# Contiguous expert lists, an early choice of the two best experts, and the last normalisation beside the last expert, in a one-core attention and mixture-of-experts kernel

## The chip, the core and the metric

The kernel runs on 1 core of one Trainium2 chip. The metric is the device time of the program in microseconds (us). Beside it stand the span of a profiled execution, which is the stretch from its first to its last recorded instruction, and the mean clock that the throttle granted to TensorE. Engines carry the profile's names: PE (TensorE matmul), PEld (its weight loads), DVE (VectorE), ACT (ScalarE), POOL (GpSimd), SP (SyncE), and a q behind a name is that engine's instruction queue.

## What is computed

A state-space attention with residual and layer norm, then a mixture of experts with residual and layer norm, over 8 x 1024 tokens of 256 features in fp32. The part that the change touches is the second half:

```python
probs = softmax(x @ router_w.T)                   # 8192 tokens, 8 experts
topw, topi = top_k(probs, 2); topw = topw / (topw.sum(-1) + 1e-06)
order = lexsort((-fw, fe))                        # per expert, by falling weight
keep = rank < capacity                            # capacity 1280
g = einsum('ecd,edf->ecf', disp, wg); u = einsum('ecd,edf->ecf', disp, wu)
eo = einsum('ecf,efd->ecd', silu(g) * u, wd)      # D = 256, F = 1024
out = zeros.at[st].add(gathered * (sw * keep))
x = layernorm(x + out)
```

`_layernorm` is (x - mean) / sqrt(var + 1e-5), without gain or offset.

## The kernel before

The program is a chain of blocks, each with its own instruction stream per engine, and engines meet at a block's end. In order: `attention` (to 1759.8 us of the span), `route` (L844, to 1836.9), `experts` (L1138, to 2656.9) and `last_norm` (L1552, to the end). Engines meet by semaphores only; the order of each engine's work is written out by hand.

**Attention** runs 16 chunks of 512 tokens in 64 slots each as pipelined stages; the last stage only closes chunk 15. The router's logits (`logits`, 64 tiles of 128 tokens by 8 experts) come out of each chunk's end. DVE sums the last rows at L567, then has nothing left in the block.

**Route** chooses the two best experts of every token on DVE in one dependent chain over all 64 tiles (L1024 to L1060: row maximum, exponential on ACT, two rounds of maximum and first-wins mask, weights), and lays the weights as `fw`, which PE turns. Ahead of the chain's second step DVE waits for all 15 tables and constants that POOL makes (L1027). Then 15 steps search each expert's capacity threshold by quarters: DVE counts against three limits (L1077), PE sums, DVE sets `found` and `limit` (L1101). In twelve of them DVE also masks a piece of expert 0's weights (L1091), and ACT (L979) and POOL (L952) split it in a high and a low part.

**Experts.** For each expert a list of its 1280 tokens is made by PE from one-hot tables that DVE builds (`prepare`: `hot_high` L1279, `values` L1289, `hot_low` L1294): 64 matmuls (L1468) with a stationary `hot_low` of 128x128 bf16 and 50 moving columns of `values`. Both were laid with the tile last, so that the stationary operand steps by 8 elements (16 bytes) and the moving one by 64. The list of expert e+1 is made in steps 5, 6, 8 and 10 of expert e's 24 steps, two eighths at a time (`PREPARE_AT`, `LIST_AT`). A step is one of 8 slices of F for one of three token chunks (4, 3, 3 tiles of 128): gate and up products (L1501), silu on ACT, product, mask and low part on DVE (L1355, L1363, L1340), high part on ACT (L1405), and three steps later the down product (L1518). ACT evicts each chunk scaled by the token's share (L1417); POOL adds its tiles to the accumulator in DRAM by indirect DMAs (L1243), and gathers the next expert's tokens (L1233).

**Last norm.** When the last scatter has landed, a block of its own reads all 8192 rows in 16 groups of 4 tiles, takes moments on DVE (L1603, L1614, L1621, L1623), the root on POOL (L1639, L1643), normalises 3 tiles on ACT (L1651) and 1 on POOL (L1634) of each group, and stores.

Of the kernel before, what the change touches and what calls it, by code (L numbers as in the profile page):

```python
# [6 lines left out]
F32 = mybir.dt.float32  # L7
F32R = mybir.dt.float32r
BF16 = mybir.dt.bfloat16
# [46 lines left out]
SLOTS = NST * DT  # L56
SEED_AT, ACC_READ_AT = (7, 10), (7, 8)
# [12 lines left out]
class Stage:  # L70

    def __init__(self, c, parity, main, front, raw, close):
        self.c, self.parity, self.other = c, parity, 1 - parity
        self.main, self.front, self.raw, self.close = main, front, raw, close
        self.fills = [n for n in FILL_AT if n in FRONT and front or n in RAW and raw or n in CLOSE and close]
# [72 lines left out]
def attention(nc, a, dram, logits, ident):  # L148

    with ExitStack() as ctx:  # L150
# [95 lines left out]
        x1_stored = sem("x1_stored")  # L246
        N_STAGED, N_WEIGHTS = 2, 8
# [75 lines left out]
        def _(pool):  # L323
# [4 lines left out]
            pool.wait_ge(consts_set, 4)  # L328
# [64 lines left out]
        def _(act):  # L393
# [65 lines left out]
            def chunk(s):  # L459
                c, parity, other = s.c, s.parity, s.other  # L460
                for slot in range(SLOTS):
# [20 lines left out]
                    for name in s.fills:  # L482
                        if READ_AT.get(name) == slot:
                            read_fill(s, name)
                    if slot == EARLY_AT and s.main:
# [51 lines left out]
        def _(dve):  # L537
# [43 lines left out]

            def chunk(s):
# [34 lines left out]
            over_chunks(dve, chunk)  # L617

# [167 lines left out]

def weight_buffers(nc, ctx):
# [13 lines left out]
    part = [sb(f"w_part{i}", [P, PIECES * PIECE], F32R) for i in range(2)]  # L801

# [3 lines left out]
    def down(t):  # L806
# [6 lines left out]
        "mask": [sb(f"w_mask{i}", [P, PIECE], I32) for i in range(3)],  # L813
# [29 lines left out]

def route(nc, a, k, w, logits, ident):  # L844

    with ExitStack() as ctx:
# [6 lines left out]
        full3 = [P, TILES, NE]  # L853
        row_max = sb("row_max", [P, TILES, 1])
        shifted = sb("shifted", full3)
        probs = sb("probs", full3)
        row_sum = sb("row_sum", [P, TILES, 1])
        top = [sb(f"top{i}", [P, TILES, 1]) for i in range(2)]
        mask = [sb(f"mask{i}", full3) for i in range(2)]
        equal = sb("equal", full3)  # L860
        key = sb("key", full3)
        key_max = sb("key_max", [P, TILES, 1])
        rest = sb("rest", full3)
        weight = [sb(f"weight{i}", [P, TILES, 1]) for i in range(2)]
        first_wins = sb("first_wins", [P, 1, NE])
# [10 lines left out]
        fw = sb("fw", [P, TG, NE, TI])  # L876
# [38 lines left out]
        TABLES = 15  # L915
# [11 lines left out]
        def _(pool):  # L927
            exact = {"allow_small_or_imprecise_dtypes": True}
            nc.gpsimd.iota(first_wins[:], [[-1, NE]], NE, 0, **exact).then_inc(made, 1)
            nc.gpsimd.iota(distance[:], [[-TI, NE], [0, TI]], 0, 1).then_inc(made, 1)  # L930
            nc.gpsimd.iota(order[:], [[1, P]], P, -1).then_inc(made, 1)
            nc.gpsimd.memset(ones[:], 1.0).then_inc(made, 1)
            nc.gpsimd.memset(half_width[:, 0:2], 0.0).then_inc(made, 1)
            nc.gpsimd.memset(half_width[:, 2:3], 2.0 * P).then_inc(made, 1)
            for j in range(3):
                nc.gpsimd.memset(quarters[:, j:j + 1], 0.25 * (j + 1)).then_inc(made, 1)
            nc.gpsimd.memset(found[:], 0.0).then_inc(made, 1)
            nc.gpsimd.memset(found4[:], 0.0).then_inc(made, 1)
            nc.gpsimd.iota(k["slot_low"][:], [[1, P], [0, QT]], 0, 0, **exact).then_inc(made, 1)
            nc.gpsimd.iota(k["slot_high"][:], [[1, CAP // P], [0, TILES]], 1, 0, **exact).then_inc(made, 1)  # L940
            nc.gpsimd.iota(k["tile_id"][:], [[1, TG], [TG, TI]], 0, 0, **exact).then_inc(made, 1)
            nc.gpsimd.iota(k["part_id"][:], [[0, TILES]], 0, 1, **exact).then_inc(made, 1)
            pool.wait_ge(made, TABLES)
# [5 lines left out]
            for p in range(PIECES):  # L949
                piece = slice(p * PIECE, (p + 1) * PIECE)  # L950
                pool.wait_ge(w["masked"], p + 1)
                nc.gpsimd.tensor_tensor(w["part"][1][:, piece], w["raw"][:, piece], w["mask"][p % 3][:].bitcast(F32),  # L952
                                        ALU.subtract).then_inc(w["low"], 1)

        @block.scalar
        def _(act):
            act.wait_ge(shifted_ready, 1)
            nc.scalar.activation(probs[:], shifted[:], ACT.Exp).then_inc(exp_ready, 1)
# [50 lines left out]
        def _(dve):  # L1009
# [14 lines left out]
            link(v.tensor_reduce(row_max[:], lg, AX.X, ALU.max))  # L1024
            v.tensor_tensor(shifted[:], lg, row_max[:].to_broadcast(full3), ALU.subtract).then_inc(shifted_ready, 1)

            dve.wait_ge(made, TABLES)  # L1027
# [6 lines left out]
            link(v.tensor_reduce(row_sum[:], probs[:], AX.X, ALU.add))  # L1034
            link(v.reciprocal(row_sum[:], row_sum[:]))
            link(v.tensor_tensor(probs[:], probs[:], row_sum[:].to_broadcast(full3), ALU.mult))

            for i in range(2):
                src = (probs, rest)[i]
                link(v.tensor_reduce(top[i][:], src[:], AX.X, ALU.max))  # L1040
                link(v.tensor_tensor(equal[:], src[:], top[i][:].to_broadcast(full3), ALU.is_equal))
                link(v.tensor_tensor(key[:], equal[:], first_wins[:].to_broadcast(full3), ALU.mult))
                link(v.tensor_reduce(key_max[:], key[:], AX.X, ALU.max))
                link(v.tensor_tensor(mask[i][:], key[:], key_max[:].to_broadcast(full3), ALU.is_equal))
                if i == 0:
                    link(v.scalar_tensor_tensor(out=rest[:], in0=mask[0][:], scalar=-2.0, in1=probs[:],
                                                op0=ALU.mult, op1=ALU.add))
            link(v.tensor_tensor(row_sum[:], top[0][:], top[1][:], ALU.add))
# [656 lines left out]
```

## Time and profile before

| | |
|---|---|
| median of 3 runs | 2703.01 us (2702.64 to 2704.26) |
| the profiled execution: own time, span | 2703.53 us, 2701.7 us |
| its mean granted clock | 0.957 |
| busy: PE, DVE, ACT, POOL | 89%, 77%, 65%, 67% of the span |
| attention / route / experts / last norm | 1759.8 / 77.1 / 820.0 / 44.8 us |

The shares are averages over four stages with different limits. A saving counts only in the stage in which the engine that saves is the one waited for, so the stages are read apart, by windows of the span and by what ended each engine's idle time (a mark such as `[2.20 <-ACT silu L1438]` gives the idle time before an instruction and what released it).

### The profile page before, as it was taken

How to read it: one execution, taken by the hardware profiler on the slowest of the kernel's cores; microseconds unless marked ns; L12 is line 12 of the kernel's file. 1: busy time of each engine (PE TensorE's matmuls, PEld its weight loads, DVE VectorE, ACT ScalarE, POOL GpSimd, SP SyncE). 2: the span in 40 equal slices, each digit the busy share in tenths (PEclk: the TensorE clock that was granted, in tenths of full speed). 3: DMA queues.
4: the chain of work that ended last, by engine and by line, in shares of the span. 5: the costliest groups of instructions: out<-in, count | busy, mean ns of one | idle time of the engine just before them, and what ended most of it. 6: DMA issues, size and time to landing. Idle time of an engine off the chain costs nothing. (4 is left out here: it accounts for less than half of the span.)

```text
span 2701.7 us, 44389 instructions
## 1 busy us (share of the span) xinstructions
PE 2394.6 (89%) x14152; PEld 1862.9 (69%) x14152; DVE 2093.6 (77%) x2860; ACT 1758.0 (65%) x2991; POOL 1802.9 (67%) x877
## 2 busy tenths in 40 slices
PE   6799999999999999999999987636999999999991
PEld 2466766766766766666666655535998988889991
DVE  0599999999999999999999999676546546546544
ACT  2688888888888888887898896531334334334334
POOL 0788987988988988888889899321434434433524
PEclk9899999999999999999999999957999999999995
DMA  2111211211211211121121111112123122122116
GB/s 69 39 48 56 71 64 56 63 64 64 63 64 57 70 61 61 61 66 64 56 71 64 55 64 55 37 50 67 34 71 69 35 74 67 35 77 62 34 21 255
DMA packets 84403, 169.87 MB, mean 63 GB/s; under 512 B 8480, under 2 KB 52000, under 8 KB 84144
## 3 DMA queue, kind: packets, MB, share of 16 engines
q1 hardware_dynamic: 68784, 145.72, 16.2%
q0 software_dynamic: 15360, 20.98, 4.6%
q8 instruction: 128, 2.10, 0.3%
q14 instruction: 131, 1.07, 0.1%
HBM read 130.49 MB, written 36.18 MB: 62 GB/s over the span
## 5 line engine op out<-in xcount | busy, mean ns | idle before, releaser
L388 POOL TENSOR_TENSOR dbu<-du,b_all 128x2048 f32<-128x2048 f32 x256 | 1162.0, 4547 | 119.9 <-DVE hst L600 119.8
L468 ACT ACTIVATE da<-delta,a_neg 128x512 f32<-128x512 f32 x1008 | 691.9, 691 | 162.7 <-DVE hst L600 145.1
L600 DVE TENSOR_TENSOR_SCAN hst<-da,dbu 128x512 f32<-128x512 f32 x504 | 590.4, 1209 | 112.0 <-POOL dbu L388 80.2
L600 DVE TENSOR_TENSOR_SCAN hst<-da,carry,dbu 128x512 f32<-128x512 f32 x504 | 618.8, 1268 | 29.0 <-ACT da L468 27.6
L1501 PE MATMUL gu<-x_part,w_part 128*128 128x384 f32 (+1 forms) x2304 | 496.3, 364 | 9.0 <-issue 8.7
L1501 PEld LDWEIGHTS gu<-x_part,w_part 128*128 128x128 f32 x2304 | 409.9, 192 | 44.6 <-issue 13.6
L698 PE MATMUL hd<-ident,hst 128*128 128x128 f32 x2048 | 322.3, 280 | 92.5 <-DVE yacc L555 69.9
L698 PEld LDWEIGHTS hd<-ident,hst 128*128 128x128 f32 x2048 | 232.0, 142 | 236.4 <-issue 108.2
L555 DVE SCALAR_TENSOR_TENSOR yacc<-hd,c_tok,yacc 128x512 f32<-128x512 f32 x512 | 374.0, 730 | 19.1 <-PE hd L698 16.8
L635 PE MATMUL gen<-xT,w_u 128*128 128x512 f32 x768 | 374.3, 601 | 15.2 <-DVE w_u L540 12.6
L1438 ACT ACTIVATE silu<-gu 128x384 f32<-128x384 f32 (+1 forms) x192 | 101.5, 528 | 435.9 <-PE gu L1501 352.5
L1355 DVE TENSOR_TENSOR silu<-silu,gu 128x384 f32<-128x384 f32 (+1 forms) x192 | 114.8, 598 | 340.6 <-ACT silu L1438 326.8
L698 PEld LDWEIGHTS w<-ident,hst 128*128 128x128 f32 x2048 | 240.1, 141 | 196.0 <-issue 101.0
L455 ACT ACTIVATE hTC<-w,c_tok 128x512 f32<-128x512 f32 x512 | 347.1, 678 | 23.5 <-PE w L698 22.8
L698 PE MATMUL w<-ident,hst 128*128 128x128 f32 x2048 | 318.3, 278 | 32.3 <-ACT hTC L455 31.1
L707 PE MATMUL acc<-ident,hTC 128*128 128x128 f32 x2048 | 308.3, 273 | 0.0
L1518 PE MATMUL dn<-w_part,hid_part 128*128 128x256 f32 x1920 | 263.2, 282 | 13.8 <-issue 8.6
L1518 PEld LDWEIGHTS dn<-w_part,hid_part 128*128 128x128 f32 x1920 | 254.4, 189 | 23.9 <-issue 12.0
L1233 POOL DMA_INDIRECT xg<-x_dram,token x80 | 82.5, 1031 | 277.7 <-DVE token L1304 255.7
L707 PEld LDWEIGHTS acc<-ident,hTC 128*128 128x128 f32 x2048 | 240.9, 141 | 0.0
L1228 POOL TENSOR_TENSOR w_part<-w_raw,w_mask 128x512 fp32r<-128x512 f32 x84 | 117.2, 1410 | 148.1 <-DVE w_mask L1319 148.1
L635 PEld LDWEIGHTS gen<-xT,w_u 128*128 128x128 f32 x768 | 129.3, 193 | 95.8 <-issue 77.2
(205 smaller groups left out, 2881.5 us busy)
## 6 DMA issues: line engine op xcount, KB each, us to landing
b_all<-b_rows SPq DMA_DIRECT2D x128, 512.0 KB, 3.8
xT<-in_xT SPq DMA_DIRECT2D x16, 514.0 KB, 5.0
x_rows<-in_x SPq DMA_DIRECT2D x16, 512.0 KB, 4.9
x_dram<-x SPq DMA_DIRECT2D x16, 512.0 KB, 3.0
acc_dram<-x SPq DMA_DIRECT2D x16, 512.0 KB, 4.3
w_raw<-in_wg SPq DMA_DIRECT2D x8, 1024.0 KB
w_raw<-in_wu SPq DMA_DIRECT2D x8, 1024.0 KB
w_raw<-in_wd SPq DMA_DIRECT2D x8, 1024.0 KB
```

The lines of the kernel that those rows point to most:

```text
L388: nc.gpsimd.tensor_tensor(dbu[DBU[n]][:], du[parity][:], b_n, ALU.mult).then_inc(dbu_ready, 1)
L455: nc.scalar.activation(hTC[(2 * n + i) % 4][:], w2_bank[:], ACT.Copy, scale=c_tok[parity][:, LB + i, RANK + NST + n:RANK + NST + n + 1]).t ...
L468: nc.scalar.activation(da_bank[t % 2][:], delta[parity][:, t, :], ACT.Exp, scale=a_neg[:, t, n:n + 1]).then_inc(da_ready, 1)
L555: nc.vector.scalar_tensor_tensor(out=yacc[parity][:, l, :], in0=hd_bank[:], scalar=c_tok[parity][:, l, RANK + NST + n:RANK + NST + n + 1], ...
L600: nc.vector.tensor_tensor_scan(hst[DBU[n]][:, t, :], decay[:], dbu[DBU[n]][:, t, :], initial, ALU.mult, ALU.add).then_inc(scanned, 1)
L635: last = nc.tensor.matmul(bank[:], w_u[:, tap, k, j * P:(j + 1) * P], xT[:, k, tap:tap + CL], start=part == 0, stop=part == parts - 1)
L698: last = nc.tensor.transpose(bank[:, t * P:(t + 1) * P], hst[DBU[n]][:, t, l * P:(l + 1) * P], ident[:])
L707: last = nc.tensor.matmul(acc_bank[i][:, t, :], hTC[(2 * n + i) % 4][:, t * P:(t + 1) * P], ident[:], start=False, stop=n == NST - 1, is_t ...
L1228: nc.gpsimd.tensor_tensor(parts[1], raw, mask_of(w, p, F32), ALU.subtract).then_inc(w_low, 1)
L1355: v.tensor_tensor(silu[n % 4][:, cols], silu[n % 4][:, cols], gu_bank[n % 2][1][:, cols], ALU.mult).then_inc(product_ready, 1)
L1501: last = nc.tensor.matmul(gu_bank[n % 2][i][:, 0:width(n)], gu_part[wp][:, i, kk, f * P:(f + 1) * P], x_part[xp][:, kk, tokens_of(j)], sta ...
L1518: last = nc.tensor.matmul(dn_bank[s // SJ][:, s % SJ, :], hid_part[hp][:, h % HS, s * P:(s + 1) * P], down_part[wp][:, f, :], start=f == 0 ...
```

## The change

1. **Two best experts early.** `best_two` runs the choice for 60 of the 64 tiles inside `attention`: half 0 on DVE at slot 12 of the closing stage, with ACT's exponential at the slot that reads the last bank, half 1 after DVE's last row work. Its tiles lie in three attention buffers that are free by then (`dbu`). `route` keeps the last 4 tiles, and waits for two tables instead of fifteen before its own constants.
2. **Split after the limit.** In the threshold search POOL's subtraction of a weight piece now also waits until the step's `limit` is written.
3. **Contiguous lists.** For experts 1 to 7 `hot_low`, `hot_high` and `values` are laid by tile: the stationary 128 columns and the 50 moving columns of a matmul lie side by side. The DVE operations that build them then have an operand that is one value repeated along the innermost axis. Expert 0's list is as before.
4. **Last normalisation beside the last expert.** The block `last_norm` is gone. Inside expert 7 SP loads the rows once the other seven experts' additions have landed, into 14 buffers cut out of list and weight buffers that are free; DVE takes moments from step 6 on (`norm_step`), POOL does `root` with var+eps, minus mean, root, shift and 1 or 2 of 4 tiles, ACT normalises 2 or 3, SP stores. Expert 7's own 1280 tokens are not added in DRAM: POOL gathers their accumulated rows (`gather_own`), adds (`add_own`), they are measured and normalised, and after all other stores have landed `write_own` overwrites their rows of the output by ten indirect DMAs.

```diff
+            def best_two(half):
+                v = nc.vector
+                if half == 0:
...
+                    link(v.tensor_reduce(tops["row_max"], scores, AX.X, ALU.max))
+                    v.tensor_tensor(tops["shifted"], scores, tops["row_max"].to_broadcast([P, EARLY, NE]), ALU.subtract
+                                    ).then_inc(top_shifted, 1)
+                    dve.wait_ge(top_exp, 1)
+                top_two(v, link, tops, EARLY, k["first_wins"][:], (half,))
+                if half == 1:
+                    link(v.tensor_tensor(k["fw"][:, :, :, 0:TI - 1].rearrange("p g e i -> p i g e"),
+                                         by_group(tops["equal"]), by_group(tops["key"]), ALU.add))
...
+                    if s.last and slot == BEST_TWO_AT:
+                        best_two(0)
...
             over_chunks(dve, chunk)
+            best_two(1)
...
                 pool.wait_ge(w["masked"], p + 1)
+                pool.wait_ge(limited, FIRST_PIECE + p + 2)
                 nc.gpsimd.tensor_tensor(w["part"][1][:, piece], w["raw"][:, piece], w["mask"][p % 3][:].bitcast(F32),
                                         ALU.subtract).then_inc(w["low"], 1)
...
-            dve.wait_ge(made, TABLES)
+            dve.wait_ge(made, FIRST_TABLES)
...
+            top_two(v, link, tops, LT, first_wins[:], (0, 1))
...
-                    v.tensor_tensor(hot_low[:, part], low.to_broadcast([P, P, QT]), k["slot_low"][:],
-                                    ALU.is_equal).then_inc(hot_ready, 1)
+                        v.tensor_tensor(hot_low_by_tile[:, part * QT:(part + 1) * QT, :],
+                                        low.rearrange("p o i -> p i o").to_broadcast([P, QT, P]),
+                                        k["slot_row"][:].to_broadcast([P, QT, P]),
+                                        ALU.is_equal).then_inc(hot_ready, 1)
...
-                                                hot_low[:, part, :, t % QT],
-                                                values[:].rearrange("p v s g i -> p (v s) (g i)")[:, :, t],
+                                                hot_low_by_slot[:, part, :, t % QT] if first else hot_low_by_tile[:, t, :],
+                                                listed_values[:, t, :],
...
+                sp.wait_ge(added, LAST * (ST * 16))
...
+            for i in range(NG):
+                if i in (1, 3):
+                    gather_own(i // 2 + 1)
+                if i == 6:
+                    add_own(0)
+                if i == 10:
+                    own_root(0)
+                if i == 13:
+                    add_own(1)
+                root(i)
+            own_root(1)
+            pool.wait_ge(own_index_step, 2)
+            for b in range(ROW_BUFFERS):
+                pool.wait_ge(stored[b], (NG - b + ROW_BUFFERS - 1) // ROW_BUFFERS * 16)
+            write_own(0)
+            own_root(2)
+            write_own(1)
+            write_own(2)
+            pool.wait_ge(own_stored, ST * 16)
```

The numbers that place the rest are `G = 4`, `NG = 16`, `ROW_BUFFERS = 14`, `ON_ACT = [3, 2, 3, 2, ...]`, `FIRST_NORM_AT, NORM_LAG = 6, 3` (moments of group i at step 6 + i, ACT's part of it at step 9 + i), `MEASURE_OWN_AT = {15: 0, 22: 1}` and `OWN_NORM_AT = 21`.

Three places show how rows move. On DVE at the end of attention, before (`resid`, `row_stats` and `row_mean_var` are the last chunk's residual rows and their moments; `logits` opens `route`):

```order
L555 SCALAR_TENSOR_TENSOR yacc<-hd,c_tok,yacc 128x512 x3
L567 TENSOR_TENSOR resid<-gen,x_rows 128x256 x2
L575 BN_STATS row_stats<-resid 128x6 x2
L580 BN_AGGR row_mean_var<-row_stats 128x2 x2
L150 UNCONDITIONAL_BRANCH
L1008 UNCONDITIONAL_BRANCH
L1024 TENSOR_REDUCE row_max<-logits 128x64
L1025 TENSOR_TENSOR shifted<-logits,row_max 128x512
```

and now (`dbu` holds the tiles of the choice):

```order
L927 SCALAR_TENSOR_TENSOR dbu<-dbu 128x480
L587 TENSOR_TENSOR resid<-gen,x_rows 128x256 x2
L595 BN_STATS row_stats<-resid 128x6 x2
L600 BN_AGGR row_mean_var<-row_stats 128x2 x2
L921 TENSOR_REDUCE dbu<-dbu 128x60
L922 TENSOR_TENSOR dbu<-dbu 128x480
L923 TENSOR_TENSOR dbu<-dbu,first_wins 128x480
L924 TENSOR_REDUCE dbu<-dbu 128x60
L925 TENSOR_TENSOR dbu<-dbu 128x480
L931 TENSOR_TENSOR dbu<-dbu 128x60
```

Eleven operations of half 0 now stand between the last `yacc` and `resid` (L927 is the last of them), thirteen of half 1 behind the last `row_mean_var`, and `route` opens with the same operations on 4 tiles (128x4 and 128x32).

On POOL in expert 7, before (`w_part` is the low part of a weight piece, `acc_dram` the accumulator):

```order
L1228 TENSOR_TENSOR w_part<-w_raw,w_mask 128x512 x4
L1243 DMA acc_dram<-eo,token 8192x256 x13
L1140 UNCONDITIONAL_BRANCH
L1626 UNCONDITIONAL_BRANCH
L1628 MEMSET minus_half 128x4
```

and now, the first group (`hot_low` is a row buffer here) and, in a second piece, the end:

```order
L1365 TENSOR_TENSOR w_part<-w_raw,w_mask 128x512 x4
L1380 DMA acc_dram<-eo,token 8192x256 x3
L1388 DMA xg<-acc_dram,token 128x256 x4
L1395 TENSOR_SCALAR var_eps<-mean_var 128x4
L1396 TENSOR_SCALAR minus_mean<-mean_var 128x4
L1399 TENSOR_TENSOR rstd<-var_eps,minus_half 128x4
L1401 TENSOR_TENSOR shift<-minus_mean,rstd 128x4
L1407 TENSOR_SCALAR hot_low<-hot_low,rstd,shift 128x256
```

```order
L1407 TENSOR_SCALAR hot_low<-hot_low,rstd,shift 128x256 x2
L1425 TENSOR_TENSOR rstd<-var_eps,minus_half 128x3
L1428 TENSOR_TENSOR shift<-minus_mean,rstd 128x3
L1436 DMA out<-eo,own_token 8192x256 x4
L1425 TENSOR_TENSOR rstd<-var_eps,minus_half 128x3
L1428 TENSOR_TENSOR shift<-minus_mean,rstd 128x3
L1436 DMA out<-eo,own_token 8192x256 x6
```

Ten of the thirteen additions in DRAM are gone; in their place stand ten gathers, sixteen roots, and ten writes behind everything.

On DVE in expert 7 a step now reads so, where before it had the first three rows only:

```order
L1645 TENSOR_TENSOR silu<-silu,gu_1 128x384
L1577 TENSOR_TENSOR hid_part<-silu,h_mask 128x512
L1653 TENSOR_SCALAR h_mask<-silu 128x384
L1585 BN_STATS stats<-hot_low 128x6 x2
L1595 BN_AGGR mean_var<-stats 128x2 x4
L1585 BN_STATS stats<-hot_low 128x6 x2
```

Eight small operations have joined each of steps 6 to 22, behind the step's mask.

## Rows read from the trace of the kernel before

**Rows 1.** Windows: length; busy us (instructions) of PE, PEld, DVE, ACT, POOL; clock; DMA share.

```profile
2592.00:2643.20 51.20, 51.20 (x350) 51.01 (x348) 21.14 (x48) 16.86 (x38) 10.91 (x7) 1.00 0.17 19
2643.20:2701.70 58.50, 0.01 (x1) 0.00 (x0) 27.89 (x160) 26.54 (x51) 32.39 (x52) 0.52 0.78 294
```

**Rows 2.** Timeline of DVE from attention's end into route (start, length).

```profile
1742.10 0.76 DVE L567 TENSOR_TENSOR resid<-gen,x_rows 128x256 f32<-128x256 f32 x2 [11.79 <-PE gen L670]
1759.88 0.69 DVE L1024 TENSOR_REDUCE row_max<-logits 128x64 f32<-128x512 f32 x1 [15.95 <-PEq L150]
1777.26 1.02 DVE L1060 TENSOR_TENSOR fw<-equal,key 128x512 f32<-128x512 f32 x1
```

**Rows 3.** Groups of DVE's instructions by shape, 1759 to 1779 us.

```profile
L1044 DVE TENSOR_TENSOR mask<-key,key_max 128x512 f32<-128x512 f32 x2 | 1.4, 692 | 0.1
L1035 DVE RECIPROCAL row_sum<-row_sum 128x64 f32<-128x64 f32 x1 | 0.6, 553 | 0.0
L1028 DVE TENSOR_SCALAR group_rest<-distance 128x128 int32<-128x128 int32 x1 | 0.2, 228 | 2.2 <-POOL part_id L942 2.2
L1049 DVE TENSOR_SCALAR row_sum<-row_sum 128x64 f32<-128x64 f32 x1 | 0.2, 196 | 0.0
```

**Rows 4.** The limit's line in the threshold search, and the timeline of one step.

```profile
L1101 DVE TENSOR_SCALAR limit<-quarters,found x13: 228/671/822, 1783.6 to 1825.0; 128x3 f32<-128x3 f32 x13
...
1797.95 1.26 POOL L952 TENSOR_TENSOR w_part<-w_raw,w_mask 128x512 fp32r<-128x512 f32 x1 [1.90 <-DVE w_mask L1091]
1798.57 0.67 DVE L1101 TENSOR_SCALAR limit<-quarters,found 128x3 f32<-128x3 f32 x1
```

**Rows 5.** Timeline of PE: transposes of contiguous tiles, then a list step (start, length).

```profile
1963.65 0.60 PE L1483 MATMUL tr<-ident,xg 128*128 128x128 f32 x4
1964.01 3.05 PE L1501 MATMUL gu<-x_part,w_part 128*128 128x512 f32 x12
...
1982.04 1.69 PE L1468 MATMUL tr<-values,hot_low 128*128 128x50 bf16 x16
1983.51 3.05 PE L1501 MATMUL gu<-x_part,w_part 128*128 128x512 f32 x12
```

**Rows 6.** Building the tables: one line on DVE, then step 1's chain on three engines.

```profile
L1294 DVE TENSOR_TENSOR hot_low<-slot_low_of,slot_low x64: 678/684/714, 1839.8 to 2502.2; 128x1024 bf16<-128x1024 uint16 x64
...
1967.23 0.49 DVE L1289 TENSOR_TENSOR values<-hot_high,tile_id 128x640 bf16<-128x640 bf16 x1
1970.86 1.18 ACT L1417 ACTIVATE eo<-dn,share 128x256 f32<-128x256 f32 x3
1972.10 1.10 PE L1518 MATMUL dn<-w_part,hid_part 128*128 128x256 f32 x7 [0.73 <-ACT eo L1417]
```

**Rows 7.** Timeline of DVE and POOL where their operations meet.

```profile
1950.14 1.29 POOL L1228 TENSOR_TENSOR w_part<-w_raw,w_mask 128x512 fp32r<-128x512 f32 x1 [0.64 <-DVE w_mask L1319]
1950.44 1.40 DVE L1340 TENSOR_TENSOR hid_part<-silu,h_mask 128x384 fp32r<-128x384 f32 x1
```

**Rows 8.** POOL: root, tile and scatter in the last block, gather, wide operation.

```profile
L1639 POOL TENSOR_TENSOR rstd<-var_eps,minus_half 128x4 f32<-128x4 f32 x16 | 16.2, 1010 | 7.7 <-DVE minus_mean L1623 7.7
L1634 POOL TENSOR_SCALAR rows<-rows,rstd,shift 128x256 f32<-128x256 f32 x16 | 8.9, 558 | 0.1
L1243 POOL DMA_INDIRECT acc_dram<-eo,token x3 | 4.7, 1552 | 14.3 <-ACT eo L1417 13.7 <-issue 0.6
L1643 POOL TENSOR_TENSOR shift<-minus_mean,rstd 128x4 f32<-128x4 f32 x16 | 3.2, 199 | 0.1
...
L1233 POOL DMA_INDIRECT xg<-x_dram,token x80: 1011/1015/1322, 1848.2 to 2523.6; - x80
...
L388 POOL TENSOR_TENSOR dbu<-du,b_all 128x2048 f32<-128x2048 f32 x256 | 1162.0, 4547 | 119.9 <-DVE hst L600 119.8
```

**Rows 9.** Timeline of POOL: expert 6's last addition, and the block change.

```profile
2577.74 1.54 POOL L1243 DMA_INDIRECT acc_dram<-eo,token  x1 [0.30 <-issue]
...
2656.97 0.10 POOL L1628 MEMSET minus_half<- 128x4 f32 x1 [6.47 <-POOLq L1140]
```

More of the change, by code:

```diff
@@ L56 @@
 SLOTS = NST * DT
+BEST_TWO_AT = 12
 SEED_AT, ACC_READ_AT = (7, 10), (7, 8)
@@ L74, in __init__ @@
         self.main, self.front, self.raw, self.close = main, front, raw, close
+        self.last = close and not main
         self.fills = [n for n in FILL_AT if n in FRONT and front or n in RAW and raw or n in CLOSE and close]
@@ L484, in chunk @@
                             read_fill(s, name)
+                    if s.last and slot == READ_AT["C1"]:
+                        act.wait_ge(top_shifted, 1)
+                        nc.scalar.activation(tops["probs"], tops["shifted"], ACT.Exp).then_inc(top_exp, 1)
                     if slot == EARLY_AT and s.main:
@@ L784 @@
 EVICT_AT = {LAG + FT_ * (j + 1) - NS if j == JC - 1 else LAG + FT_ * (j + 1): j for j in range(JC)}
+G = 4
+NG = TILES // G
+ROW_BUFFERS = 14
+IN_LIST, FREE_ROWS = 5, 2
+ON_ACT = [3 - i % 2 for i in range(NG)]
+FIRST_NORM_AT, NORM_LAG = 6, 3
+MEASURE_OWN_AT = {15: 0, 22: 1}
+OWN_NORM_AT = 21
+LAST = NE - 1
 def weight_buffers(nc, ctx):
@@ L812, in weight_buffers @@
         "gu_part": [gate_up(t) for t in part], "down_part": [down(t) for t in part],
-        "mask": [sb(f"w_mask{i}", [P, PIECE], I32) for i in range(3)],
+        "mask_all": mask, "mask": [mask[:, i * PIECE:(i + 1) * PIECE] for i in range(3)],
         "loaded": sem("expert_loaded"),
@@ L851, in sem @@
             return ctx.enter_context(nc.semaphore(name))
[L853 to L865, printed above, removed]
+        fw, first_wins = k["fw"], k["first_wins"]
+        tops = {name: sb(f"last_{name}", [P, LT, NE])[:] for name in TOP_WIDE}
+        tops.update({name: sb(f"last_{name}", [P, LT, 1])[:] for name in TOP_THIN})
         distance = sb("distance", [P, NE, TI], I32)
@@ new lines, in normalise, with own_tiles @@
+            def normalise(i):
+                pool.wait_ge(shift_ready, i + 1)
+                for g in range(ON_ACT[i], G):
+                    nc.gpsimd.tensor_scalar(rows[i % ROW_BUFFERS][:, g, :], rows[i % ROW_BUFFERS][:, g, :],
+                                            rstd[i][:, g:g + 1], shift[i][:, g:g + 1], ALU.mult, ALU.add
+                                            ).then_inc(normed_pool, 1)
+            def own_tiles(j):
+                return slice(CHUNK[j][0], CHUNK[j][0] + CHUNK[j][1])
```

460 lines of the change are left out of this document (301 added, 159 removed).

## The prediction

> **What bounds the kernel now.** I read the windows first, since the four stages have different limits. In the last 51.2 us of the experts PE is busy throughout at the full clock, while DVE has 21.1, ACT 16.9 and POOL 10.9 us of work [rows 1]. In the 58.5 us behind the last product PE does nothing, DVE works 27.9, ACT 26.5 and POOL 32.4 us, and the DMA engines are busy 78% of the time [rows 1]. So PE's idle end could be filled, from engines with 30 to 40 us to spare beside PE. The timeline of DVE shows two holes of 11.79 and 15.95 us at attention's end, and then the choice of experts as one chain from 1759.88 to 1777.26 + 1.02 = 1778.28, 18.4 us in which nothing else advances [rows 2, 3]. In the threshold search the same 3-element operation takes 228 or 671 ns [rows 4]: the long ones end when POOL's weight operation ends (1797.95 + 1.26 = 1799.21; 1798.57 + 0.67 = 1799.24). In the experts PE bounds, so what DVE, ACT and POOL do there counts only where PE then waits.
>
> The profiled execution took 2703.5 us by its own time, 0.5 above the median of the three runs; the sum starts from it.
>
> **1. Early choice of the two best.** In route 17 wide operations of 0.69 us (the first of [rows 3] stands for all) now run on 4 tiles instead of 64. Their price there is bounded by the small row of 0.196 us above and by nothing below; I take 0.20: 17 x 0.49 = 8.3 us. The final sum goes from 1.02 to about 0.2: 0.8. Two reciprocals of 0.553 go to about 0.2: 0.7. The wait of 2.2 us for POOL's last table is gone, as only the first two tables are asked for: 2.2. Together **-12.0** (bounds -10 and -14). The moved work is 24 operations of 0.2 to 0.7 us: each half is about 7 us (ten or seven wide ones at 0.65, a reciprocal, the small rest), half 0 in the hole of 11.79, half 1 in that of 15.95 [rows 2]. Both fit; without that cover half 0 would delay the residual sum, and half 1 route's start, by as much. The work runs beside POOL's small operations of the last layer norm, which then may wait as the limit does: +0.7 (0 to 2).
>
> **2. Split after the limit.** Twelve steps fall from 671 to 228 ns: 12 x 0.44 = **-5.3**. POOL's 1.26 us operation then lies beside the two counts and must be over before the next mask. If it delayed that as much as it now delays the limit, the gain would be 0: bounds 0 and -5.3, and I take the latter, since the counts read one tensor and are not on the list of long ones.
>
> **3. Lists.** Sixteen list products take 1983.51 - 1982.04 = 1.47 us, 92 ns each [rows 5]. The trace has no contiguous bf16 product of this shape. Four transposes with contiguous fp32 tiles of 128 columns take 1964.01 - 1963.65 = 0.36 us, 90 ns each [rows 5]; they have twice the bytes in the stationary tile and 2.6 times the columns. So the bounds are 92 ns (nothing gained) and 45 (half of 90, if bytes set the pace). I take 60, nearer to the lower, because both operands shrink against that row: 64 x 32 ns = 2.05 us, and as PE shows no idle time at a list step this comes off the path whole. With 7 lists that is **-14.4** (bounds 0 and 7 x 64 x 47 ns = -21).
>
> By the Trainium skill, TensorE: Matmul & The Clock Gate, section Weight-path perf modes, a bf16 load of 128 columns takes the fast path "packed or strided", so the layout of the stationary tile would not matter, and the sum would end near 2671; that is the first rival below. No row of this trace settles it.
>
> Against this stands DVE's side. A `hot_low` operation is 684 ns for 1024 elements, `values` 0.49 us for 640 [rows 6]; an fp32 operation of two sources takes 0.69 us for 512 [rows 3], which is half the pace. If the repeated operand puts the tables on that pace, 1024 elements take about 1.23 and 640 about 0.82 us. Bounds of the added time per list are 0 and 8 x 0.55 + 6 x 0.33 = 6.4 us. I take the slow pace. Most lies in steps where DVE waits for silu. In step 1 DVE is full: two tables (0.66 us longer) push the mask behind them, then ACT's copies and its eviction at 1970.86, for which PE already waits 0.73 us [rows 6]. So +0.65 for six experts: **+3.9**.
>
> The Trainium skill, VectorE: DVE Perf Modes, section What auto-detection actually checks, wants every tensor 16-bit with step 1 or -1 for the doubled pace, so by it the slow pace holds; without it this term would be 0.
>
> **4. Last normalisation.** I keep the old clock for expert 7. Expert 6's last addition is issued until 2579.28; landing and block change together took 6.47 us at the end [rows 9], so SP's loads and POOL's gathers start at about 2585, and four gathers of 1.02 + 0.30 bring POOL to 2590. Sixteen roots are three operations of 0.20 and one of 1.01, 1.6 us each; 24 tiles cost 0.56 each [rows 8]: 39 us. Between them stand six gathers (7.9), two own additions of 1792 elements, by the 4.55 us for 2048 about 4.0, and two own roots, 2.4 [rows 8]. That is 53 us: 2643.5, if POOL never waits. But DVE's load in these 51 us rises from 21.1 to about 44 (27.9 of moments, less some 5 that POOL takes over), and an operation that meets the other engine's grows by 0.85 (0.55 to 1.40) [rows 7]. Once per root that is 13.6: 2657. I take this end, as DVE is then busy nearly all the time. Behind it: the last store 4, ten writes of 1.31 (as a gather) to 1.85 (as an addition), taken 16, one own root 1.2, landing 4 (each landing at most 6.5, as above). End 2682 against 2701.7: **-19.5** (bounds: no growth and cheap writes, 2665, -37; dear writes and landings of 6.5, 2690, -12). PE's own work is not shortened; it is late only if ACT, which takes tiles at three-step distance from the moments, waits for POOL's shift ahead of a silu.
>
> **Sum.** -12.0 + 0.7 - 5.3 - 14.4 + 3.9 - 19.5 = -46.6; 2703.5 - 46.6 = 2656.9, so **2657 us**.
>
> **Rivals.**
> - *The lists bring nothing*: PE's pace does not depend on the step of its operands. For it: strided bf16 and contiguous fp32 run at the same 90 ns. Against: the fp32 row has more bytes and columns. 2656.9 + 14.4 = 2671. Chance 0.18.
> - *POOL is late and ACT stalls PE in the last expert*: DVE, ACT and POOL are each filled to over 80% there, and ACT waits for a shift in front of a silu. Then expert 7 ends at 2690 or some us later, the term is -7 to -12: 2664 to 2669. Chance 0.15.
> - *Cheaper than taken*: no growth of POOL's operations, tables at the old pace, lists at the lower bound. Together 13.6 + 3.9 + 6.7 = 24; three quarters of it, 18, gives 2639. Chance 0.10.
> - *The choice is not hidden*: ACT's exponential comes late because ACT serves the last chunk first, and half 0 (7 us) falls on the path: 2664. Chance 0.03.
> - *Slower*: DVE's tables become PE's bound. The 350 products of the last 51.2 us, 21 to a step of three tiles, make a step 3.1 us and DVE's own part of it 1.3 [rows 1]; at four tiles that is 4.1 and 1.7. Two tables at 1.23 bring DVE to 4.2, with tokens and weights to split beyond PE's step, and each list's added 6.4 us is exposed, 7 x 6.4 = 45, with no gain on PE: 2703.5 - 16.6 + 45 - 19.5 = 2712. It decides where DVE's row at a list step has no idle time left and PE waits for `hot_low`. Against: the lists are built from step 1 on and read at 5. Chance 0.04.
>
> **Numbers.** The forecast has 0.50, between 2642 and 2670. The range that takes in the first two rivals, and the third, with 5 to 7 us more on each side for the bounds of the small terms, is 2634 to 2678; beyond it lie the slower case and mixtures of bounds. A difference under 0.2% (5.4 us) can't be told from none here. Faster 0.94: all cases but the last one. Slower 0.04. Same 0.02, for a partial form of the last.
>
> **What would show it.** Right: 3-element limits all near 228 ns; the weights `fw` ready 6 us, not 18, after route's start; sixteen list products in about 0.96 us; tables near 1.23 us on DVE; some 24 us between POOL's last root and the end. Wrong: list products still at 92 ns, `resid` more than 12 us after the last `yacc`, idle time of PE in the last expert released by ACT, or a loop of the search still near 3.2 us.

## The result: 2644.7 us, 2.1% shorter than before

Eight runs of the changed kernel have a median of 2644.74 us (2640.46 to 2647.51); eight runs of the kernel before, on the same chips, 2701.50 (2699.95 to 2704.26). The ratio is 0.9788, with a 95% interval of 0.9778 to 0.9799: some 57 us less, where 46.6 were forecast. The profiled execution has a span of 2643.8 us, 57.9 below that of before.

The page of the profile after, its head and its engines (busy us, share of the span, instructions):

```profile
span 2643.8 us, 44482 instructions
PE 2371.5 (90%) x14152; PEld 1837.5 (70%) x14152; DVE 2152.7 (81%) x2883; ACT 1755.4 (66%) x2991; POOL 1849.9 (70%) x936
```

DVE and POOL work more than before (2152.7 against 2093.6 us, and 1849.9 against 1802.9) in a shorter span. Where the time went is read from DVE's timeline at five borders; the row before of each is in [rows 2] or in the second fence. After:

```profile
1760.78 0.18 DVE L1110 TENSOR_REDUCE last_row_max<-logits 128x4 f32<-128x32 f32 x1 [8.24 <-PEq L152]
1768.52 0.21 DVE L1122 TENSOR_TENSOR fw<-last_equal,last_key 128x32 f32<-128x32 f32 x1
...
1823.08 0.49 DVE L1501 TENSOR_TENSOR hot_high<-slot_high_of,slot_high 128x640 bf16<-128x640 uint16 x1 [0.54 <-PEq L941]
1849.25 0.69 DVE L1645 TENSOR_TENSOR silu<-silu,gu 128x512 f32<-128x512 f32 x1 [5.46 <-ACT silu L1751]
...
2520.80 0.69 DVE L1645 TENSOR_TENSOR silu<-silu,gu 128x512 f32<-128x512 f32 x1 [1.87 <-ACT silu L1751]
```

and the three borders of before that are not yet shown:

```profile
1837.23 0.49 DVE L1279 TENSOR_TENSOR hot_high<-slot_high_of,slot_high 128x640 bf16<-128x640 uint16 x1 [0.55 <-PEq L846]
1864.28 0.69 DVE L1355 TENSOR_TENSOR silu<-silu,gu 128x512 f32<-128x512 f32 x1 [6.38 <-ACT silu L1438]
...
2557.61 0.69 DVE L1355 TENSOR_TENSOR silu<-silu,gu 128x512 f32<-128x512 f32 x1 [1.87 <-ACT silu L1438]
```

`row_max` opens route, `hot_high` opens the first list, the two rows of `silu` are expert 0's and expert 7's first product. So the stretches are (start of one row to start of the next, the last to the span's end):

| stretch | before | after | difference |
|---|---|---|---|
| to route's start | 1759.88 | 1760.78 | +0.9 |
| route | 77.35 | 62.30 | -15.05 |
| first list, to expert 0's first product | 27.05 | 26.17 | -0.9 |
| experts 0 to 6 | 693.33 | 671.55 | -21.8 |
| expert 7 to the end | 144.1 | 123.0 | -21.1 |

Route and expert 7 repeat within 0.1 and about 1 us over the traces of the experiments below that leave them alone, experts 0 to 6 within some 3 us; the first stretch varies by several us from execution to execution. The experiments are therefore read by these stretches first, and by their ratio to the kernel before second, each with its interval; a ratio's half width is near 0.002, 5 us.

**Route.** The operations on 4 tiles take 0.18 to 0.21 us, and the weights are there 1768.73 - 1760.78 = 7.95 us after route's start instead of 18.40 [rows 2]. The chain would have been shorter still but for a wait that was not foreseen. DVE's three constant operations, around 0.23 us before [rows 3], in the timeline after, with POOL's work beside them:

```profile
1761.26 0.74 DVE L1115 TENSOR_SCALAR group_rest<-distance 128x128 int32<-128x128 int32 x1
1761.40 0.53 POOL L1021 MEMSET ones<- 128x512 f32 x1
1761.41 0.67 DVE L1116 TENSOR_SCALAR behind<-order 128x128 f32<-128x128 int32 x1
1761.88 1.48 POOL L1022 IOTA slot_low<- 128x1024 uint16 x1
1762.11 1.33 DVE L1117 TENSOR_SCALAR same_expert<-group_rest 128x128 f32<-128x128 int32 x1
```

They now start at once instead of after the last table, and so run beside POOL's long constants: 2.74 us where 0.68 would do, each ending near an end of POOL's. (The 2.74 is a sum of durations; the first two overlap.) Most of the 2.2 us that the shorter wait was to win is lost again.

**Expert lists.** The list step of PE [rows 5], after, and DVE's lines that build the tables [rows 6]; then step 1's end on DVE and PE:

```profile
1963.41 0.58 PE L1790 MATMUL tr<-values,hot_low 128*128 128x50 bf16 x16
1963.84 3.04 PE L1823 MATMUL gu<-x_part,w_part 128*128 128x512 f32 x12
```

```profile
L1529 DVE TENSOR_TENSOR hot_low<-slot_low_of,slot_row x56: 1205/1218/1222, 1867.2 to 2467.0; 128x1024 bf16<-128x1024 uint16 x56
...
L1501 DVE TENSOR_TENSOR hot_high<-slot_high_of,slot_high x8: 493/1350/1362, 1823.1 to 2432.0; 128x640 bf16<-128x640 uint16 x8
L1519 DVE TENSOR_TENSOR values<-hot_high,part_id x7: 816/816/817, 1859.9 to 2438.7; 128x640 bf16<-128x640 bf16 x7
```

```profile
1947.04 1.35 DVE L1501 TENSOR_TENSOR hot_high<-slot_high_of,slot_high 128x640 bf16<-128x640 uint16 x1
1948.42 0.83 DVE L1519 TENSOR_TENSOR values<-hot_high,tile_id 128x640 bf16<-128x640 bf16 x1
1952.21 1.19 ACT L1717 ACTIVATE eo<-dn,share 128x256 f32<-128x256 f32 x3
1953.45 1.70 PE L1840 MATMUL dn<-w_part,hid_part 128*128 128x256 f32 x12 [1.76 <-ACT eo L1717]
```

Sixteen products take 1963.84 - 1963.41 = 0.43 us instead of 1.47, 27 ns each. The tables are slow, as forecast: 1218 ns for `hot_low`, 816 for a `values`; but `hot_high` takes 1350. In step 1 two tables then take 2.18 us instead of 0.98, and PE waits 1.76 us for ACT's eviction, where it waited 0.73 [rows 6].

**Expert 7.** PE's waits and POOL's end in the timeline after:

```profile
2588.27 3.79 PE L1823 MATMUL gu<-x_part,w_part 128*128 128x384 f32 x12 [2.48 <-DVE silu L1645]
2597.51 1.66 PE L1840 MATMUL dn<-w_part,hid_part 128*128 128x256 f32 x9 [2.28 <-ACT eo L1717]
...
2618.34 1.10 POOL L1407 TENSOR_SCALAR hot_low<-hot_low,rstd,shift 128x256 f32<-128x256 f32 x2
2619.41 0.85 POOL L1425 TENSOR_TENSOR rstd<-var_eps,minus_half 128x3 f32<-128x3 f32 x1
2623.11 1.13 POOL L1436 DMA_INDIRECT out<-eo,own_token  x1 [2.58 <-ACT eo L1731]
2636.30 0.98 POOL L1436 DMA_INDIRECT out<-eo,own_token  x1 [0.30 <-issue]
```

Expert 7 takes 97.9 us from its first product on DVE to its last product on PE (2617.42 + 1.30), where before it took 85.6 (2557.61 to 2643.2): ACT waits for POOL's shift ahead of a silu, and PE for ACT and DVE. POOL works from its first group, at 2553.8, without a gap of note until the last group is normalised at 2619.4; ten writes of 0.98 us each, 1.28 apart, follow.

### The profile page after: what moved, and what is told of

The parts are those of the page before. It is cut to its first block and busy times, and to the rows that moved or that the text cites. A ratio compares the mean times of both kernels' runs of the same rounds, so it can differ in the third digit from the quotient of the medians.

```text
span 2643.8 us, 44482 instructions
## 1 busy us (share of the span) xinstructions
PE 2371.5 (90%) x14152; PEld 1837.5 (70%) x14152; DVE 2152.7 (81%) x2883; ACT 1755.4 (66%) x2991; POOL 1849.9 (70%) x936
## 5 line engine op out<-in xcount | busy, mean ns | idle before, releaser
L471 ACT ACTIVATE hTC<-w,c_tok 128x512 f32<-128x512 f32 x512 | 347.0, 678 | 25.2 <-PE w L745 24.4
```

The source lines that it names most:

```text
L471: nc.scalar.activation(hTC[(2 * n + i) % 4][:], w2_bank[:], ACT.Copy, scale=c_tok[parity][:, LB + i, RANK + NST + n:RANK + NST + n + 1]).t ...
```

## The experiments

Expectations are quoted as they were put down ahead of each run. All kernels differ from the changed kernel by the diff shown.

### Which part brings what

**Lists as before.** `first` chooses the old layout.

```diff
                 if i == 1:
                     dve.wait_ge(values_step, e * (NV + 1) + 1)
+                first = True
...
             def make_list(e, parts, first):
+                first = True
```

> The change with all eight lists laid as before (part 3 undone, parts 1, 2 and 4 kept). The theory that the contiguous lists are worth the 21.8 us by which experts 0 to 6 are shorter in the trace of after: the time is 2644.7 + 22 = about 2666 us, and sixteen list products take 1.47 us again. The rival, that the lists bring the 10.5 us that were forecast and the rest comes from other waits in the experts that happened to fall well: about 2655 us.

Ratio 0.9866 (0.9849 to 0.9882), that is 0.0078 or 21 us above the changed kernel. The stretch of experts 0 to 6 is 690.83 us (1842.35 to 2533.18), 19.3 more than after and within 2.5 us of before; route (62.30) and expert 7 (122.6) stay. The lists and their tables are made in steps 0 to 12 of each expert. From product to product on DVE these add up, over experts 0 to 6, to 393.2 us here, 392.1 before and 373.5 after, and to 374.5 to 377.2 in the five experiments below that keep the lists of after. So the lists are worth 16 to 20 us, and the rival at 10.5 falls. Steps 13 to 23 take 301.3 us before, 298.1 after, 297.7 here, and 291 to 301 in all the traces, without regard to the lists: a part of the 21.8 is not theirs.

**Without the wait for the limit.**

```diff
-                pool.wait_ge(limited, FIRST_PIECE + p + 2)
```

> The change without POOL's added wait for the limit (part 2 undone alone). The theory that POOL's weight operation holds up the limit operation: the 3-element operation is back at 0.67 us in twelve steps of the search, the loop is 12 x 0.44 = 5.3 us longer, 2650 us. The rival that the counts beside POOL's operation pay for the wait now and nothing was gained: 2645 us.

Ratio 0.9799 (0.9783 to 0.9816), which alone would not tell 3 us from none. The stretch does: route takes 66.90 us instead of 62.30, so the wait is worth 4.6 us. The limit's line after, and without the wait:

```profile
L1164 DVE TENSOR_SCALAR limit<-quarters,found x13: 228/229/230, 1774.1 to 1811.3; 128x3 f32<-128x3 f32 x13
```

```profile
L1163 DVE TENSOR_SCALAR limit<-quarters,found x13: 228/670/825, 1772.0 to 1813.3; 128x3 f32<-128x3 f32 x13
```

The other 0.7 of the forecast 5.3 has a place: between the search's two phases the limits stand 4.56 us apart after (1790.41 to 1794.97) and 4.13 before (1801.73 to 1805.86), as POOL's operation (1790.72 to 1792.08) now lies beside the one on DVE that makes the second key. That one takes 1.63 us (L1169) instead of 0.69 (L1106), 0.9 more, while the limit ahead of it is 0.5 shorter.

**The choice late again.**

```diff
-                    if s.last and slot == BEST_TWO_AT:
-                        best_two(0)
...
-            best_two(1)
...
-            scores = lg[:, TILES - LT:, :]
+            scores = lg
...
-            top_two(v, link, tops, LT, first_wins[:], (0, 1))
+            top_two(v, link, tops, TILES, first_wins[:], (0, 1))
```

> Part 1 undone but for its table order: the choice runs over all 64 tiles inside route again, nothing of it in attention; route still waits for two tables only. The theory that the early choice took the wide operations off the path and was hidden: from the first row maximum to the weights 7.95 us become 17.8 (17 x 0.49 + 0.8 + 0.7), the stretch from the last yacc to route's start stays within 0.5 us of 29.1, and the time is 2644.7 + 9.8 = 2654.5 us. The rival that the early work held up the last layer norm on POOL through the shared port: that stretch gets shorter by 1 to 2 us and the time is 2653.

Ratio 0.9825 (0.9804 to 0.9846), 10 us above the changed kernel; route takes 72.12 us, 9.82 more. As this run keeps the order of the tables and the wait for two of them, the other 0.6 of the chain's 10.45 us is what is left of the 2.2. From the last `yacc` to route's start there are 28.77 us (1728.06 to 1756.83) against 29.09 (1731.69 to 1760.78). As this stretch lies between 27.4 and 30.8 us in the other traces, it shows no cost of the early work, and excludes none below 1.5 us. Within it the residual sum starts 11.32 us after the last `yacc` without, and 11.74 with the early work: half 0 fills its hole to the end. It takes 11.0 us (1732.36 to 1743.39), as one of its operations took 2.00 us beside two POOL operations of 5.07 together, and it waited 2.22 us for the exponential. POOL's rows there are longer too: the two take 4.64 in this run and in before, and the root of the last layer norm 1.33 us in after against 1.02, together 0.7 us more. Whether this reaches route's start is lost in the scatter.

**The last normalisation as a block of its own.** `norm_rows`, the norm and own-token steps of all engines in expert 7 are left out, and the block of before is put back.

```diff
+        last_norm(nc, dram, out)
...
-                        if 0 <= n - FIRST_NORM_AT <= NG:
-                            norm_step(n - FIRST_NORM_AT)
...
-            for i in range(NG):
...
-                root(i)
...
+            scatter(NE - 1, (NE - 1) % 2, JC - 1)
+            pool.wait_ge(added, NE * ST * 16)
```

> Part 4 undone alone: the last normalisation is a block of its own behind the experts again, expert 7's tokens are added in DRAM. The theory that part 4 is worth the 21.1 us by which the stretch from expert 7's first product to the end is shorter: 2644.7 + 21.1 = about 2666 us, the stretch back at 144 us. The rival that expert 7 gained mainly from the earlier list and weights: 2655 us.

Ratio 0.9870 (0.9850 to 0.9890), 22 us above; expert 7 to the end takes 144.3 us (2522.66 to 2667.0), and the stretches ahead of it stay as after. Part 4 is worth 21.3 us.

The four parts undone one by one add up to 19.3 + 4.6 + 9.8 + 21.3 = 55.0 us; with the 0.6 of the table order and the 2.5 by which the experts are shorter than before even with the old lists, that is the 57.9 by which the span fell, to within 0.2.

### Which operand sets PE's pace in a list

**Only the stationary operand contiguous**, and **only the moving operand contiguous**:

```diff
+                first = first or i <= NV
...
-                listed_values = (values_by_slot.rearrange("p v s g i -> p (g i) (v s)") if first else
-                                 values_by_tile.rearrange("p g i v s -> p (g i) (v s)"))
+                listed_values = values_by_slot.rearrange("p v s g i -> p (g i) (v s)")
```

```diff
+                first = first or i > NV
...
-                                                hot_low_by_slot[:, part, :, t % QT] if first else hot_low_by_tile[:, t, :],
+                                                hot_low_by_slot[:, part, :, t % QT],
```

> Only hot_low (the stationary operand) is laid by tile for experts 1 to 7; hot_high and values (the moving operand) are laid as before. The theory that the step of the stationary operand sets PE's pace: sixteen list products stay at 0.43 us, and since DVE's hot_high and values are back at 0.49 us (1.35 and 0.83 in after), the experts' steps 1 and 2 lose their extra 1.0 and 0.7 us for six experts, about 10 us: 2635 us. The rival that the moving operand's step of 64 elements sets it: 1.47 us, and 2644.7 + 29 - 10 = 2664 us. If both matter: in between.

> Only hot_high and values (the moving operand) are laid by tile for experts 1 to 7; hot_low (the stationary operand) is as before. The theory that the stationary operand's step sets PE's pace: sixteen list products take 1.47 us, and with the slow hot_high and values still there the time is 2644.7 + 7 x 4.2 = about 2674 us. The rival that the moving operand sets it: 0.43 us and about 2645 us.

A list step of PE in the timeline of the first:

```profile
1965.25 1.55 PE L1791 MATMUL tr<-values,hot_low 128*128 128x50 bf16 x16
1966.59 3.05 PE L1824 MATMUL gu<-x_part,w_part 128*128 128x512 f32 x12
```

and of the second:

```profile
1961.73 1.16 PE L1792 MATMUL tr<-values,hot_low 128*128 128x50 bf16 x16
1962.73 3.04 PE L1825 MATMUL gu<-x_part,w_part 128*128 128x512 f32 x12
```

| stationary, moving | 16 products, us | ns each | experts 0 to 6, us | ratio (95%) |
|---|---|---|---|---|
| strided, strided (before) | 1.47 | 92 | 693.33 | 1 |
| contiguous, strided | 1.34 | 84 | 685.01 | 0.9857 (0.9840 to 0.9873) |
| strided, contiguous | 1.00 | 62 | 684.11 | 0.9834 (0.9818 to 0.9851) |
| contiguous, contiguous (after) | 0.43 | 27 | 671.55 | 0.9788 (0.9778 to 0.9799) |

Neither the theory nor the rival came in either run; 1.34 and 1.00 us are the case that the first expectation names last, that both matter. Neither operand sets the pace alone. A moving operand with a step of 64 elements costs 84 ns by itself, a stationary one with a step of 8 elements 62 ns, both together 92, near the larger and far from the sum. In steps 0 to 12 the two runs take 389.5 and 388.4 us, against 393.2 with neither and 373.5 with both. It looks as if the two reads run beside each other and the slower one counts; a change of one alone therefore hides most of its worth. The Trainium skill, TensorE: Matmul & The Clock Gate, section Weight-path perf modes, gives the read pattern of the fast load as "packed or strided". What the prediction drew from it, that the layout of the stationary tile would not matter, does not hold here: with the moving operand contiguous the step of the stationary one alone is worth 35 ns, 62 against 27.

The two runs also separate DVE's side: `hot_low` takes 1218 ns in the first and 684 in the second, `values` 485 and 820. Each table is slow where its operand is one value repeated, whatever the layout of the other tables. This agrees with the Trainium skill, VectorE: DVE Perf Modes, section What auto-detection actually checks, by which the doubled pace for two sources wants every tensor 16-bit with step 1 or -1.

### What is given back

**ACT two steps later in expert 7.**

```diff
-FIRST_NORM_AT, NORM_LAG = 6, 3
+FIRST_NORM_AT, NORM_LAG = 6, 5
```

> ACT normalises group i at step 11 + i instead of 9 + i, so that it hardly waits for POOL's shift in front of a silu. The theory that POOL alone sets the end of expert 7 and PE's waits there (12.3 us in after) cost nothing: the last product comes 6 to 12 us earlier, POOL's last root stays, and the time is within 3 us of 2644.7. The rival that PE's waits are on the path: 2633 to 2638 us.

Ratio 0.9781 (0.9760 to 0.9803): no difference. Expert 7 to the end takes 122.1 us. The last product comes 94.7 us after expert 7's first (2612.27 - 2517.61), only 3.2 earlier, since DVE now waits up to 3.9 us for POOL's addition of the own tokens instead of ACT for the shift. POOL's last group ends 97.7 us after the first product, against 98.6. The half of the expectation on PE missed, the half on the end held: PE's waits moved and the end did not.

**Two small operations from POOL to DVE.**

```diff
-                pool.wait_ge(aggregated, (i + 1) * G)
-                nc.gpsimd.tensor_scalar(var_eps[i][:], mean_var[i][:, :, 1], EPS, None, ALU.add).then_inc(var_ready, 1)
-                nc.gpsimd.tensor_scalar(minus_mean[i][:], mean_var[i][:, :, 0], -1.0, None, ALU.mult
-                                        ).then_inc(var_ready, 1)
...
+                if i > 0:
+                    dve.wait_ge(aggregated, i * G)
+                    v.tensor_scalar(var_eps[i - 1][:], mean_var[i - 1][:, :, 1], EPS, None, ALU.add).then_inc(var_ready, 1)
+                    v.tensor_scalar(minus_mean[i - 1][:], mean_var[i - 1][:, :, 0], -1.0, None, ALU.mult
+                                    ).then_inc(var_ready, 1)
```

> POOL's two small operations per group (var+eps, minus mean) are on DVE, behind the moments of the same step. The theory that POOL sets the end: POOL's 16 groups are 16 x 0.65 us shorter, the last root and with it the end come 10 us earlier, about 2634 us. The rival that DVE is as full as POOL there, so that the group's moments come later instead: 2643 us or more.

Ratio 0.9757 (0.9737 to 0.9777), 8 us below the changed kernel. POOL's last group is done at 2609.52, 88.0 us after the first product at 2521.49 instead of 98.6, and expert 7 to the end takes 113.5 us instead of 123.0. With the run before it this shows that POOL set the end in the changed kernel.

```profile
2609.52 1.14 POOL L1421 TENSOR_TENSOR rstd<-var_eps,minus_half 128x3 f32<-128x3 f32 x1
2614.36 1.09 POOL L1432 DMA_INDIRECT out<-eo,own_token  x1 [3.42 <-DMA out<-hot_low]
```

**Tables two steps later, and a row table for `hot_high`.** The first tables of a list are built two steps later, the last two where they were, and its products are made in steps 7 to 10.

```diff
-PREPARE_AT = {1: (0, 1), 2: (2, 3), 3: (4, 5), 4: (6, 7), 5: (8, 9), 7: (10, 11), 9: (12, 13)}
-LIST_AT = {5: (0, 1), 6: (2, 3), 8: (4, 5), 10: (6, 7)}
+PREPARE_AT = {3: (0, 1), 4: (2, 3), 5: (4, 5), 6: (6, 7), 7: (8, 9), 8: (10, 11), 9: (12, 13)}
+LIST_AT = {7: (0, 1), 8: (2, 3), 9: (4, 5), 10: (6, 7)}
...
+            nc.gpsimd.iota(k["high_row"][:], [[0, 1], [1, ST]], 1, 0, **exact).then_inc(made, 1)
...
+                               k["high_row"][:].rearrange("p (o q) s -> p o q s", o=1).to_broadcast([P, TG, TI, ST]))
```

> The change with the tables of experts 1 to 7 built two steps later (steps 3 to 9, two operations each, instead of 1 to 9), the list products in steps 7 to 10, and hot_high read from a row table with step 1 instead of one with a step of 64 elements. The theory that some 10 us of the lists' 30 us are given back because the slow tables lie in steps 1 to 3, where DVE is full: hot_high falls from 1.35 to 0.82 us, steps 1 and 2 are back at 4.3 and 5.4 us, and the stretch of experts 0 to 6 falls from 671.5 to about 662 us; the time is 2635. The rival that the slow tables cost the same wherever they stand, as DVE then holds up steps 6 to 9: no shorter than 671 us, 2645.

Ratio 0.9725 (0.9706 to 0.9743), 17 us below the changed kernel; experts 0 to 6 take 658.27 us, 13.3 less, of which 9.3 are in steps 0 to 12 (364.2 us). `hot_high`'s line, which in after had a median of 1350 ns:

```profile
L1502 DVE TENSOR_TENSOR hot_high<-slot_high_of,high_row x7: 815/818/819, 1860.1 to 2428.0; 128x640 bf16<-128x640 uint16 x7
```

Between products on DVE, step 1 now takes 4.29 us (5.33 after, 4.30 before) and step 2 4.77 (6.04, 5.37). So the tables cost some 10 us where they stood and little where DVE waits for silu: 364.2 is 29 below the old lists, all that the products save. The run changes the place and `hot_high` together; the faster `hot_high` may have brought up to 7 x 0.53 = 3.7 of the 9.3 us, and how the rest divides was not run apart.

**Both**, and **both with three of four tiles on ACT a step later**:

```diff
-ON_ACT = [3 - i % 2 for i in range(NG)]
-FIRST_NORM_AT, NORM_LAG = 6, 3
+ON_ACT = [3 for i in range(NG)]
+FIRST_NORM_AT, NORM_LAG = 6, 4
```

> The later tables and POOL's two small operations on DVE together. If the two losses are independent, as they lie in different experts: 2644.7 - 10 - 9 = 2626 us. If the earlier run of the experts moves a transfer against another: 2632 us.

> As the run with both, and ACT normalises three of four tiles in every group, a step later, so that POOL has 16 tiles instead of 24. The theory that POOL still sets expert 7's end: 8 x 0.56 = 4.5 us less, 2621 us. The rival that PE and DVE are the bound there by then: as the run with both, within 2 us.

Ratios 0.9709 (0.9691 to 0.9727), median 2623.6 us, and 0.9715 (0.9696 to 0.9734), 2622.7 us. The version with both is some 21 us faster than the changed kernel and 78 faster than the kernel before; 9 of the 21 are in expert 7 (113.6 us) and 10 in experts 0 to 6 (661.47; the three runs with these tables give 658.3, 661.5 and 654.9 there, a scatter of steps 13 to 23, as steps 0 to 12 take 364.2 to 364.4 in all three). The further shift to ACT brings nothing, and expert 7 to the end takes 116.6 us, 3.0 more: with 4.5 us less work POOL's last group is done 87.8 us after the first product (2587.54 - 2499.73) as against 88.1 (2597.11 - 2509.03), but its first write now waits 6.44 us for the last store:

```profile
2587.54 1.15 POOL L1422 TENSOR_TENSOR rstd<-var_eps,minus_half 128x3 f32<-128x3 f32 x1
2595.40 1.09 POOL L1433 DMA_INDIRECT out<-eo,own_token  x1 [6.44 <-DMA out<-hot_low]
```

There POOL no longer sets the end alone. Its waits for DVE's `minus_mean` add up to 9.3 us, with a longest of 3.1, where they are 4.9 with both: the work that it lost became waiting for DVE, which is the rival of the expectation.

## Why the prediction was right, and where it missed

The time, 2644.7 us, lies in the range and 12 us under the forecast. Its four terms:

1. *Early choice: -12.0, and +0.7.* Measured -10.45 in before's and after's chains, of which 9.82 by the run that undoes all but the table order. The price of a small operation, 0.20, was right (0.18 to 0.21). The step that missed is the 2.2 us for the shorter table wait, of which 0.6 came: the constants beside it ran into POOL's. No cost of the work in attention shows beyond the scatter, but half 0 was put at 7 us and takes 11.0, its hole to the last 0.1 us; the 0.7 for POOL is there in POOL's rows, and could not be told from the scatter in the stretch.
2. *Split after the limit: -5.3.* Measured -4.6. The limits within the phases take 0.23 us; at the change of phase the key's operation takes 0.9 us more.
3. *Lists: -14.4 and +3.9.* This is the term that was mis-sized, on both sides. A product takes 27 ns, not 60: below the bound of 45, which supposed that the time goes with the bytes of a contiguous fp32 row. Four list steps save 4 x 1.04 = 4.2 us per list, 7 x 4.2 = 29. In steps 0 to 12 the experts are 18.6 us shorter after, so the tables cost not 3.9 but some 10: step 1 is 1.0 us longer where 0.65 was forecast, but so is step 2 by 0.7, which the forecast took as covered, and `hot_high` is slower than the slow pace. Six experts with 1.7 us are 10.2. The net is -18.6 instead of -10.5. The span fell by 57.9 us, 11.3 more than forecast: the lists hold 8 of these, steps 13 to 23 of the experts some 3 for which no run shows a cause, and the misses of the other terms cancel. That the two misses inside the lists, 15 and 6 us, offset each other in part is luck.
4. *Last normalisation: -19.5.* Measured -21.1, and 21.3 by its undoing. On before's clock for expert 7 (add 36.81) POOL's last group ends at 2656.2, forecast 2657; from there to the end are 24.4 us, forecast 25.2. That POOL is the bound there was right; that its end fits to 1 us is luck. The forecast added 0.85 us per root, 13.6 in all, for operations that meet DVE's. In the trace the longer rows of POOL's groups and gathers add only some 4.7 us, and most of the rest lies between the operations, which the forecast did not count: a group without a longer row takes 2.06 us from var+eps to its tiles, not 1.6, as each operation starts some 0.1 us behind the one before it. Such a group, and one longer `shift` (0.20 elsewhere):

```profile
2594.53 0.62 POOL L1401 TENSOR_TENSOR shift<-minus_mean,rstd 128x4 f32<-128x4 f32 x1
...
2600.72 0.24 POOL L1395 TENSOR_SCALAR var_eps<-mean_var 128x4 f32<-128x4 f32 x1
2602.78 1.11 POOL L1407 TENSOR_SCALAR w_raw<-w_raw,rstd,shift 128x256 f32<-128x256 f32 x2
```

Of the rivals, the one without any gain from the lists falls by its own experiment. ACT's wait for the shift in front of a silu, the second, did happen, and with it a sign that the prediction had named for being wrong, idle time of PE that ACT ends (2.28 us). PE's part of expert 7 got 12.3 us longer by waits for ACT and DVE; but PE was not what the end waited for, so the price did not come. The slower case did not occur: DVE's tables lengthen mainly two steps, not all.

## What to carry to other kernels

Measure the contiguous form of both operands of a small product together: changing one alone showed 4 to 5 us of 20 in the steps that make the lists. Before work is moved onto an engine with idle time, look at which steps hold that time: the tables cost some 9 us more here in the steps in which DVE is full than two steps later, a part of which is the slower `hot_high`. Where the tail of a kernel is filled with work, add up the slowest engine's list there: here the waits of PE and ACT cost nothing as long as POOL's list was the longest.

## What the runs showed that was not expected

- A table operation of 640 elements takes 0.49 us with every operand contiguous along the innermost axis, 0.82 with one repeated value, and 1.35 when the second source also steps by 64 elements; with that source as a row it is back at 0.82.
- POOL's constants and tables, which read nothing, held up DVE's single-source operations (2.74 us for 0.68). The Trainium skill, SBUF — State Buffer, section SBUF: two separate sides, tells of an exclusive lock of the port that DVE and GpSimd share, held by whichever started first for its whole instruction. The rows agree in that each of DVE's three ends within 0.15 us behind an end of POOL's, here with POOL operations that only write; but the first of DVE's rows starts 0.14 us ahead of the POOL row with which it ends.
- A plain indirect write takes POOL 0.98 us, an accumulating one 1.55 [rows 8].
- After a wait of PE of 2.5 us in expert 7 the granted clock fell. The windows of that stretch (length, busy us of PE, PEld, DVE, ACT, POOL, then the clock):

```profile
2580.00:2588.00 8.00, 5.79 (x39) 5.58 (x38) 7.72 (x30) 3.86 (x9) 7.31 (x11) 1.00 0.20 80
2588.20:2592.00 3.80, 3.73 (x13) 3.74 (x14) 3.80 (x16) 1.88 (x4) 3.36 (x7) 0.58 0.61 251
2603.00:2611.00 8.00, 8.00 (x55) 8.00 (x54) 7.93 (x23) 6.52 (x14) 7.23 (x12) 1.00 0.44 172
```

The granted clock is 0.58 of 2.4 GHz there, so mostly at the 1.2 GHz level, and twelve products take 3.79 us where they take 2.28 at the full clock. A wait of 2.5 us cost PE 1.5 more.
